# A gated cross-attention block with a quantised MLP: weights quantised in slices beside attention and gate-up, with blocks laid across partitions

## The edit

The weights are no longer quantised ahead of attention. Gate and up are gathered in their natural rows, transposed once on PE, stored to memory and gathered back so that partition p holds four neighbouring columns of the reordered matrix: a block of 16 then lies across four partitions. VectorE takes the maxima within a partition (heads 4 to 7), and the maxima over partitions and the spreading of the scales go by stores and reloads through memory. The quantisation is cut into 16 slices of 688 columns, one for each head from the fifteenth on: GpSimd divides, ScalarE adds the rounding constant, VectorE takes it off and multiplies by the step, GpSimd casts to float16, VectorE takes the low half, a transfer puts the high half in its place. The down weights are gathered after attention (blocks across 8 or 16 partitions, so no transpose), their scales are made during gate-up tiles 0 to 3, and their 11 units are quantised at tiles 4 to 9 by GpSimd and ScalarE. The transposes of activations read every fourth (or second) column to match. x is loaded at the start. The loops of attention and gate-up are written out; that of down stays.

```diff
-        WR = H[:, 0:IT * 2 * N]
-        wst = [WR[:, it * 2 * N:(it + 1) * 2 * N] for it in range(IT)]
-        WDR = XG[:, 0:NT * HID]
-        NWB = IT * 2 * NB + NT * HB
-        wsc = XG[:, NT * HID:NT * HID + 2 * NWB]
-        ws, wr = wsc[:, 0:NWB], wsc[:, NWB:2 * NWB]
-        assert NT * HID + 2 * NWB <= NT * TOK - 256
-
+        nat = [GT[:, it * 2 * N:(it + 1) * 2 * N] for it in range(IT - 1)] + [WDG[:, 0:2 * N]]
+        wst = [XG[:, i * 2 * N:(i + 1) * 2 * N] for i in range(4)]
+
+
+        GQ, UW = P // 4, HID // 2
...
-            sp.wait_ge(gu_gathered, NT * 16)
             for t in range(TILES):
-                sp.dma_start(X[:, t * N:(t + 1) * N], x[t * P:(t + 1) * P, :]).then_inc(x_loaded, 16)
-            for it in range(IT):
-                sp.wait_ge(w_quantised, NT + it + 1)
-                sp.dma_start(wt_scratch[it * P:it * P + rows(it), :], wst[it][0:rows(it), :]).then_inc(gu_stored, 16)
+                sp.dma_start(X[:, t * N:(t + 1) * N], x[t * P:(t + 1) * P, :]).then_inc(x_loaded[t // E], 16)
...
+            def gate_up_scales(g):
+
+                if g == FIRST_TOP + 4:
+                    sp.wait_ge(w_tops_taken, 8)
+                    sp.dma_start(gu_tops, g_top).then_inc(w_stored, 16)
+                    sp.wait_ge(w_stored, 16)
+                    for c in range(4):
+                        sp.dma_start(g_wide[c * GQ:(c + 1) * GQ, :].rearrange("b (q o) -> b q o", q=4),
+                                     gu_tops.rearrange("(b q) o -> b q o", q=4)[:, :, c * CW:(c + 1) * CW]).then_inc(w_tops_back, 16)
+                if g == FIRST_TOP + 7:
+                    sp.wait_ge(w_top_row, 1)
+                    sp.dma_start(tops[0:1, :].rearrange("a p -> p a"), W_MAX[:, 0:1]).then_inc(w_stored, 16)
+                    sp.wait_ge(w_stored, 2 * 16)
+                    sp.dma_start(g_all, tops[0:1, :].broadcast_to([P, P])).then_inc(w_top_all, 16)
+                if g == FIRST_TOP + 9:
+                    sp.wait_ge(w_inverse, 4)
+                    sp.wait_ge(w_steps_ready, 1)
+                    for i, small in enumerate((g_r, g_s)):
+                        for c in range(4):
+                            sp.dma_start(gu_scales[i][:, c * CW:(c + 1) * CW], small[c * GQ:(c + 1) * GQ, :]).then_inc(w_stored, 16)
+                    sp.wait_ge(w_stored, 10 * 16)
+                    for i, wide in enumerate((g_inv, g_step)):
+                        sp.dma_start(wide, gu_scales[i].rearrange("b (q o) -> b q o", q=1).broadcast_to([GQ, 4, GU])).then_inc(w_scales_spread, 16)
+
+            def place_upper(i):
+
+                if i % 2 == 1 and 0 <= i < SLICES:
+                    sp.wait_ge(w_lower, i + 1)
+                    unit = i // 2
+                    sp.dma_start(gu_hi(unit // 2, unit % 2), g_up[unit % 2]).then_inc(w_placed[unit % 2], 16)
...
+            for it in range(8):
+                store_gate_up(it)
+            stack(0, 0, 0)
+            stack(0, 0, 1)
+            for it in range(8, IT):
+                store_gate_up(it)
+            stack(0, 1, 0)
+            stack(0, 1, 1)
             load_ctx(1, 0)
-            passes_ahead(sp, attention_pass)
+            for ii in range(PAIRS):
+                attention_pass(ii, min(2, PAIRS - 1 - ii))
...
+            sp.wait_ge(w_tops_taken, 8 + DG)
+            sp.dma_start(down_tops, d_top).then_inc(w_stored, 16)
+            sp.wait_ge(w_stored, 11 * 16)
+            sp.wait_ge(down_cleared, 1)
+            for c in range(8):
+                for g in range(DG):
+                    nq, nb = (8, 16) if g < DG - 1 else (16, 6)
+                    sp.dma_start(d_wide[c * DQ:c * DQ + nb, g * 8 * DC:(g * 8 + nq) * DC].rearrange("b (q o) -> b q o", o=DC),
+                                 down_tops[0:nq * nb, g * N + c * DC:g * N + (c + 1) * DC].rearrange("(b q) o -> b q o", b=nb)
+                                 ).then_inc(w_tops_back, 16)
...
+            for i, wide in enumerate((d_inv, d_step)):
+                for g in range(DG):
+                    nq, nb = (8, 16) if g < DG - 1 else (16, 6)
+                    sp.dma_start(wide[0:nq * nb, g * N:(g + 1) * N],
+                                 down_scales[i][g * DQ:g * DQ + nb, :].rearrange("b (q o) -> b q o", q=1).broadcast_to([nb, nq, N])
+                                 ).then_inc(w_scales_spread, 16)
+            for k in range(IT):
+                sp.wait_ge(w_lower, SLICES + k + 1)
+                sp.dma_start(wd_hi(k)[0:rows(k), :], d_up[k % 3][0:rows(k), :]).then_inc(w_placed[k % 3], 16)
...
+                    divide_gate_up(ii * 4 + n - FIRST_DIVIDED)
+                    cast_gate_up(ii * 4 + n - FIRST_DIVIDED - 3)
+
+            def gather_gate_up():
+                for i in range(4):
+                    pool.wait_ge(t_stored[i], len(range(i, IT, 4)) * 32)
+                for j in range(NT):
+                    pool.indirect_dma_start(GT[:, j * GU:(j + 1) * GU], None, wt_scratch,
+                                            bass.IndirectOffsetOnAxis(ap=idx_in_q[:, j:j + 1], axis=0)).then_inc(w_gathered, 16)
+
+            def divide_gate_up(i):
+                if 0 <= i < SLICES:
+                    since(pool, w_scales_spread, 2 * 16)
+                    nc.gpsimd.tensor_tensor(gu_slice(i), gu_slice(i), g_inv[:, gu_columns(i)], ALU.mult).then_inc(w_divided, 1)
+
+            def cast_gate_up(i):
+                if 0 <= i < SLICES:
+                    since(pool, w_quantised, i + 1)
+                    since(pool, w_placed[i // 2 % 2], i // 4 * 16)
+                    nc.gpsimd.tensor_copy(gu_cast(i), gu_slice(i)).then_inc(w_upper, 1)
...
+            pool.wait_ge(w_lower, SLICES)
+            for k in range(IT):
+                r = rows(k)
+                pool.indirect_dma_start(down_unit(k), None, w_down_t,
+                                        bass.IndirectOffsetOnAxis(ap=idx_mid_q[0:r, k:k + 1], axis=0)).then_inc(w_gathered, 16)
...
+                for k in D_TILES.get(t - 1, ()):
+                    lower_down(k)
+                for k in D_TILES.get(t, ()):
+                    divide_down(k)
+                for k in D_TILES.get(t, ()):
+                    quantise_down(k)
+
+            def divide_down(k):
+                w = down_unit(k)
+                since(pool, w_scales_spread, (2 + 2 * DG) * 16)
+                nc.gpsimd.tensor_tensor(w, w, d_inv[0:rows(k), down_columns(k)], ALU.mult).then_inc(w_divided, 1)
+
+            def quantise_down(k):
+                w = down_unit(k)
+                since(pool, w_rounded, SLICES + k + 1)
+                nc.gpsimd.tensor_tensor(w, w, d_step[0:rows(k), down_columns(k)], ALU.mult).then_inc(w_quantised, 1)
+
+            def lower_down(k):
+                r = rows(k)
+                since(pool, w_upper, SLICES + k + 1)
+                nc.gpsimd.tensor_tensor(wd_lo(k)[0:r, :], down_unit(k), d_up[k % 3][0:r, :], ALU.subtract).then_inc(w_lower, 1)
...
+            def gate_up_transpose(it):
+
+                pe.wait_ge(nat_gathered[it // 4], len(range(it // 4 * 4, min(it // 4 * 4 + 4, IT))) * 16)
+                if it >= 3:
+                    pe.wait_ge(gu_staged, it - 2)
                 r = rows(it)
+                b = 2 * (it % 3)
                 for w in range(2):
                     for jt in range(NT):
-                        c = jt * GU + w * HID + it * P
-                        last = nc.tensor.transpose(PS[0:r, b + w, jt * P:(jt + 1) * P], GT[:, c:c + r], ident[:, :])
+                        c = w * N + jt * P
+                        last = nc.tensor.transpose(PS[:, b + w, jt * P:jt * P + r], nat[it][0:r, c:c + P], ident[0:r, 0:r])
                 last.then_inc(gu_transposed, 1)
...
+            for it in range(8):
+                gate_up_transpose(it)
...
             project_k(0, 0)
-            gate_up_weights_back(3, 6)
+            for it in range(8, IT):
+                gate_up_transpose(it)
             pe.wait_ge(qk_upper_ready, 1)
             pe.wait_ge(qk_lower_ready, 1)
             project_q(0, 1)
-            gate_up_weights_back(6, 9)
             project_k(0, 1)
-            gate_up_weights_back(9, 12)
             project_v(0, 0, (0, 1))
+            pe.wait_ge(gu_staged, IT)
...
-                    last = nc.tensor.transpose(PS[:, 6 + u, jt * P:(jt + 1) * P], qa[0][:, jt * P:(jt + 1) * P], ident[:, :])
+                    last = nc.tensor.transpose(PS[:, 6 + u, jt * P:(jt + 1) * P],
+                                               qa[0].rearrange("p (b j) -> p j b", j=NT)[:, jt, :], ident[:, :])
...
+            def raise_gate_up(i):
+                if 0 <= i < SLICES:
+                    since(act, w_divided, i + 1)
+                    nc.scalar.activation(gu_slice(i), gu_slice(i), ACT.Identity, bias=ROUND).then_inc(w_rounded, 1)
...
+                    g = ii * 4 + n
+                    top_gate_up(2 * (g - FIRST_TOP))
+                    top_gate_up(2 * (g - FIRST_TOP) + 1)
+                    scale_gate_up(g)
```

(137 more changed lines are left out.)

348 lines of the change are left out of this document (161 added, 187 removed).

## The computation

```python
def _int4_block_qdq(w):
    out, C = w.shape
    wb = w.reshape(out, C // BLK, BLK)
    s = jnp.maximum(jnp.max(jnp.abs(wb), axis=-1, keepdims=True) / 7.0, 1e-08)
    q = jnp.round(jnp.clip(wb / s, -8.0, 7.0)) * s
    return _ste(wb, q).reshape(out, C)
...
def _L0_ffn_ref(x, w_gate, w_up, w_down, ri_in, ri_mid):
    ...
    A, g = _quant_act(x2, ri_in, SELECT)
    Wg = _quant_w(w_gate, ri_in, SELECT)
    Wu = _quant_w(w_up, ri_in, SELECT)
    gate = A @ Wg.T * g
    up = A @ Wu.T * g
    h = jax.nn.silu(gate) * up
    Am, gm = _quant_act(h, ri_mid, SELECT)
    Wd = _quant_w(w_down, ri_mid, SELECT)
    y = Am @ Wd.T * gm
    return y.reshape(B, L, -1)
x = x + jnp.tanh(g_xattn[0]) * _L0_xattn_ref(_layernorm(x, axis=-1), ctx_4096, ctx_4096, L0_xattn_Wq, ...)
x = x + jnp.tanh(g_ffn[0]) * _L0_ffn_ref(_layernorm(x, axis=-1), L0_ffn_w_gate, L0_ffn_w_up, ...)
```

## Baseline

| | before |
|---|---|
| median of 3 runs | 819.61 us (817.48 to 822.43) |
| time of the profiled execution | 819.53 us |
| span of its profile | 817.5 us |
| mean granted TensorE clock | 0.916 |
| PE busy | 624.4 us (76%) |
| DVE busy | 636.1 us (78%) |
| ACT busy | 363.7 us (44%) |
| POOL busy | 327.8 us (40%) |
| DMA | 55.93 MB, 68 GB/s |

### Its profile

One profiled execution on the slowest core, in us unless ns is written; L12 is line 12 of the kernel. 1 busy time (PEld: TensorE's weight loads), 2 busy tenths in 40 slices (PEclk: granted clock), 3 DMA queues, 4 the chain that ended last, 5 costly groups with the idle time before them and its releaser, 6 DMA issues.

```text
span 817.5 us, 13657 instructions
## 1 busy us (share of the span) xinstructions
PE 624.4 (76%) x4488; PEld 356.4 (44%) x4488; DVE 636.1 (78%) x1227; ACT 363.7 (44%) x459; POOL 327.8 (40%) x332
## 2 busy tenths in 40 slices
PE   0650067888888888654799999999999259999997
PEld 0540044455454545443355555555555134444443
DVE  0899869678787878787678878878885789999990
ACT  0562167898988888852211121121121124333331
POOL 6945521455555555421312112112110256666631
PEclk9885579899999999895799999999999769999999
DMA  5843651122222121146200000000000001111111
GB/s 152 344 173 135 211 187 52 34 75 67 71 66 81 57 81 58 35 130 206 69 35 1 0 0 0 0 0 0 1 26 1 0 0 53 51 64 51 51 53 65
DMA packets 35827, 55.93 MB, mean 68 GB/s; under 512 B 6240, under 2 KB 20576, under 8 KB 35280
## 3 DMA queue, kind: packets, MB, share of 16 engines
q1 hardware_dynamic: 31648, 37.19, 14.0%
q0 software_dynamic: 4144, 18.29, 6.3%
HBM read 30.94 MB, written 18.22 MB: 60 GB/s over the span
## 4 chain that ended last, share of the span: by engine, by line
DVE 46%; PE 27%; issue 12%; ACT 7%; DMA 3%; POOL 2%; DVEq 1%; SPq 1%; POOLq 0%; ACTq 0%
PE PS L928 19%; DVE H L1372 4%; DVE XG L1661 3%; DVE XG L1662 3%; DVE mixed L1346 3%; DVE XG L1264 2%; DVE H L1268 2%; DVE mixed L1697 2%; PE PS L747 2%; ACT H L1094 2%; DVE w_gu L1300 1%; DVE H L1365 1%; POOL w_down L475 1%; ACT H L1066 1%; DVE H L1279 1%
## 5 line engine op out<-in xcount | busy, mean ns | idle before, releaser
L928 PE MATMUL PS<-w_gu,mixed 128*128 128x464 f16 (+1 forms) x1152 | 230.1, 359 | 5.6 <-DVE mixed L1565 4.6
L928 PEld LDWEIGHTS PS<-w_gu,mixed 128*128 128x128 f16 x1152 | 112.4, 98 | 115.1 <-issue 8.8
L980 PE MATMUL PS<-w_down,qa_all 128*128 128x512 f16 (+1 forms) x352 | 105.4, 381 | 0.0
L512 POOL TENSOR_TENSOR H<-H 128x1024 f16<-128x1024 f32 x32 | 78.5, 2452 | 57.4 <-ACT H L1100 56.7
L1346 DVE TENSOR_REDUCE mixed<-PS 128x2 f32<-128x1024 f32 x64 | 78.0, 1218 | 9.1 <-PE PS L747 4.2
L571 POOL TENSOR_TENSOR qa_all<-qa_all,a_blk 128x512 f32<-128x512 f32 x16 | 16.9, 1057 | 156.1 <-DVE qa_all L1486 156.1
L1174 ACT ACTIVATE mixed<-PS,sc 128x464 f32<-128x464 f32 (+1 forms) x48 | 30.6, 637 | 105.4 <-PE PS L928 105.4
L1094 ACT ACTIVATE H<-PS 128x1024 f32<-128x1024 f32 x64 | 65.7, 1026 | 19.4 <-PE PS L772 18.1
L1572 DVE SCALAR_TENSOR_TENSOR H<-PS,sc,mixed 128x464 f32 (+3 forms) x48 | 33.3, 694 | 45.2 <-ACT mixed L1174 45.0
L1100 ACT CAST H<-H 128x1024 f16<-128x1024 f32 x64 | 66.9, 1046 | 1.5
L980 PE MATMUL PS<-w_down,mixed 128*128 128x512 f16 (+1 forms) x176 | 66.9, 380 | 0.0
(11 more groups left out here) (184 smaller groups left out, 1198.5 us busy)
## 6 DMA issues: line engine op xcount, KB each, us to landing
H<-XG SPq DMA_DIRECT2D x192, 32.0 KB, 1.8
wt_scratch<-H SPq DMA_DIRECT2D x10, 512.0 KB, 2.7
H<-in_x SPq DMA_DIRECT2D x16, 256.0 KB, 5.1
qa_all<-in_ctx_in SPq DMA_DIRECT2D x16, 256.0 KB, 2.7
x_scratch<-H SPq DMA_DIRECT2D x16, 256.0 KB, 2.0
xt_scratch<-H SPq DMA_DIRECT2D x16, 256.0 KB, 3.0
xg<-x_scratch SPq DMA_DIRECT2D x16, 256.0 KB, 2.7
out_y<-xg SPq DMA_DIRECT2D x16, 256.0 KB, 2.1
```

The lines of the kernel that those rows point to most:

```text
L512: nc.gpsimd.tensor_tensor(p_lo[slot], p32[half], p_hi[slot], ALU.subtract).then_inc(p_lower_ready[half], 1)
L928: last = nc.tensor.matmul(PS[:, 2 * w + slot, 0:w_n], a[u][:, jt * P:(jt + 1) * P], b[:, cc:cc + w_n], start=(k == 0), stop=(k == 3 * NT - 1))
L980: last = nc.tensor.matmul(PS[:, 6 + u, :], a[u][0:r, it * P:(it + 1) * P], b[0:r, it * N:(it + 1) * N], start=(k == 0), stop=(k == 3 * IT ...
```

## A guess before measuring

It saw little room in attention (DVE busy 81%, ACT 89%) and PE busy 98% in gate-up. Start -67, attention +33, step between +7, gate-up +12: -15 us, 804 us; range 775 to 832.

## Measured

Slower: a run takes 9.6% more time than it did.

The changed kernel takes 897.42 us (median of 4 runs, 895.9 to 900.96), the kernel before 818.65 us (4 runs): a ratio of 1.096, 95% interval 1.091 to 1.101. It is 78.8 us slower. The profiled execution has a span of 895.1 us; the granted clock is 0.851 where it was 0.916.

A forecast was written before the change was run, and what follows sets the result against it.

The forecast's parts named there:

- attention could start 67 us earlier: Start of attention: first stack of score operands at 55 us instead of 122.40 us, -67 us.
- the term for attention: Attention: slices +17 us, eight maxima about 8, scales, reciprocals and their round trips through memory another 8; +33 us.
- The strongest way to the other side: Attention: scale round trips block SyncE and GpSimd queues, growth 60 us instead of 33, time 831 us; chance of slower 0.23.
- 9 us of waiting: Gate-up, second tile: 48 small transfers take 30 us, of which 9 show; part of +12 us.
- 3 us of work: Gate-up: added DVE work of 3 us, part of +12 us.
- A second term: Attention: a maximum over 1376 elements takes 1.5 us, scaled from the 1024-column rows.
- The eight maxima of heads 8 to 11: Attention: eight maxima add about 8 us, part of +33 us.
- The slices of 688 columns: Attention from the fifteenth head: round-back 1.25 us, low half 0.8, period nearer 7.7 us; +17 us for 16 slices.
- The step from attention to gate-up: Between attention and gate-up: column maxima and gathers of the down weights add about 7 us.
- The strided transposes and the loops written out: Transposes of activations and the written-out loops: taken as zero.

The follow-up runs named there:

- the other edits: Changed kernel without memory round trips of either kind of scales, maxima read in a row, x1 of the first eight tiles stored earlier: 832.65 us.

## Afterwards

### Why the prediction was wrong

The prediction was 804 us, 15 us faster; measured were 897.42 us, 78.8 us slower. The largest single cause is that in-order engines stood still while the scales of the weights went to memory and back: with those trips left out, and every operation of the engines kept, the kernel took 848.73 us, 48.7 us less. That kernel is still 3.7% slower than the one before: VectorE is busy 62.6 us more in attention and 28.4 us more in gate-up than before, these two stages take 60.6 and 21.2 us more and the step between them 22.6, and that uses up the 75 us gained at the start. The scales cross partitions in the new layout, and the change sends them through memory for it: maxima out and back, their overall maximum out and back, scales out and back, once for gate and up and once for down.

- That attention could start 67 us earlier was right in kind and a little low in size: the first row maximum came 74.9 us earlier (55.2 instead of 130.1 us).
- The step that failed most is the term for attention, "scales, reciprocals and their round trips through memory another 8". The trips of gate and up alone cost 32.5 us (864.95 us without them). The 8 us is about what the work alone took: with all trips left out, the maxima read in a row and x1 stored first, heads 13 to 15, where that work falls, took 28.6 us together, 7.6 more than before. So the trips had in effect been put at nothing. The trace has them as three stops: VectorE 16.1 us for the reloaded maxima, 8.1 us for the overall maximum, GpSimd 13.7 us for the spread scales.
- Two delays make up a stop. The consumer was placed one head of 7 us behind the store, and the trip took 14.3 us (165.84 to 180.13 us). And SyncE's queue asked late: the last maximum was done at 150.25 us, but its store stood behind the transfers of other heads and went at 165.84 us, when VectorE had already stood still since 164.0. Each engine in order also held back the heads behind its wait. The strongest way to the other side had named blocked queues, of SyncE and GpSimd, with 60 us instead of 33 for attention; attention grew by 96, and two of the three stops were VectorE's.
- In gate-up the same: 9 us of waiting were set for the 48 small reloads, and 3 us of work. VectorE did wait 9.0 us for them, and the reloads took 32 us where 30 were estimated. But the two later trips, of the overall maximum and of the scales, were left out of the sum (GpSimd alone waited 15.9 us for the scales), and the stage grew by 35.9 us instead of 12. Leaving the trips of the down scales out gave 16.2 us back.
- A second term was mis-sized by its access pattern. A maximum over 1376 elements was put at 1.5 us, scaled from a row maximum that reads its elements in a row; with the elements 11 KB apart it took 2.53 us. Read in a row it took 1.58, and the kernel 879.97 us, 17.4 us less, of which the ten shorter maxima of attention explain 9.5. The eight maxima of heads 8 to 11 were to cost 8 us; those heads took 46.4 us together, 20.0 more than before. The Trainium skill, SBUF — State Buffer, "Door 1: The DMA port swizzle", says that accesses that move on to a new 16-byte line each time pay a penalty; these two durations agree with it.
- The slices of 688 columns were put too low: the last twelve heads took 8.3 us each where 7.7 was said, so the growth over the 6.67 us of a head was 1.6 us instead of 1.0. Part of it is not VectorE's own work. With GpSimd's 27 divisions left out on top of the other edits, the kernel went from 832.65 to 818.8 us, and VectorE's same 1203 operations from 655.5 to 639.3 us. Some of VectorE's operations with all inputs in SBUF stretch while GpSimd runs (1.72 instead of 0.69 us for 512 columns); the prediction added VectorE's own durations and asked nothing of what the two engines do to each other. The Trainium skill, SBUF — State Buffer, "SBUF: two separate sides", calls the port pair that the two share an exclusive lock, held for the whole instruction, between a GpSimd operation that reads SBUF and a VectorE operation with two SBUF inputs. The trace agrees: the operation of 0.69 us has two such inputs and gains 1.03 us, about one GpSimd operation (1.1 to 1.4 us there), and one with an input in PSUM stays at 0.69. Not every such operation is caught; another over 512 columns stays at 0.68 us. The estimates themselves don't follow from their rows either: in proportion to 1024 columns the steps of a slice come to 0.82 us each, where 1.25 and 0.8 us were put. They took 0.90 and 0.87 us in the median and 2.24 and 1.95 at most.
- The step from attention to gate-up grew by 20.4 us instead of 7. Storing x1 ahead of the last halves gave 892.7 us, 4.7 us less and within the uncertainty. In the trace VectorE is busy 16.8 us more in this step, with the last slices and the column maxima of the down weights; whether that is what lengthens it no run tested.
- The prediction gave nothing to the gathering of the weights from memory in their new layout. In the trace it fills the DMA engines (95% from 70 to 85 us, 388 GB/s). In that stretch a context load landed after 9.96 us, where 2.8 is the median, TensorE waited for it, and the fourth head came 7.8 us late. No run tested it.
- The strided transposes and the loops written out were put at zero, and they are near it: the transposes of the down stage take 305 ns in the mean where they took 294, that stage 179.6 us where it took 179.4, and an undisturbed tile of gate-up 14.8 to 15.0 us where it took 15.1.
- TensorE's granted clock was left out too. Between first and last row maximum it was 0.80 where it had been 0.97, and the first product of the scores took 463 ns in the mean instead of 396; with all trips left out it was 0.85. What this adds to the time was not tested, so some of what the trips cost may come through it.

Taken together: without trips, with the maxima in a row and x1 stored first the kernel took 832.65 us, 64.8 us less than the changed kernel, and without GpSimd's divisions 13.9 less again. The forecast lies 93.4 us below the measured time. These figures don't fill that gap one for one, since the forecast already held some 9 us of waiting and the work of the maxima and slices: even without trips, strides and divisions the kernel takes 818.8 us, 15 us above the forecast.

### What to carry to other kernels

Moving work from ahead of a full pipeline into it saves only what the pipeline has spare on every in-order queue; add up not just each engine's durations but, for each trip through memory, the time from its request to its use, and put the use that much later in the queue, and the store early enough in the queue that sends it. (No run here moved the use or the store; they only left the trips out.) Size a reduction by the stride of its reads, and VectorE's operations with all inputs in SBUF by what GpSimd does at the same time. A chain that ended last in which SyncE's queue and DMA rise to 13% and 12%, from 1% and 3%, in an engine-bound kernel was the sign of such waits here; with the trips left out it had 0% and 1%.

### What the runs showed of the hardware

- A store of 128 single numbers, one from each partition (512 bytes in all), took 8.12 us, and its reload to all partitions 4.50 us, both from the chain of the kernel after:

```profile
204.81 8.12 DMA tops<-sc
212.94 4.50 DMA XG<-tops
```

- Issues that follow each other on SyncE's queue took 0.63 to 0.68 us each, small or large: 48 of 24 to 32 KB in 31.97 us, six of 256 KB in 4.10 us, two of 1376 KB in 1.26 us. So small transfers are counted by number.
- Maxima over four elements 11 KB apart took 1.6 times as long as over four neighbours (2.53 and 1.58 us for 344 maxima).
- The same operation of VectorE over two SBUF inputs of 512 columns took 0.69 us with GpSimd nearly idle and 1.72 us beside its operations on the weights; reductions in SBUF (1.575 us) and an operation with an input in PSUM (0.69 us) took the same in both stretches.
